# Score matmuls of two heads on the two halves of TensorE's rows, with K stored without zero padding

## The diff under test

K is kept as kT, laid out as qT is, both heads below one another in 128 partitions. A score matmul reads only the 64 partitions of its head from kT and qT, so the product runs over 64 rows of TensorE. The matmuls of the two heads of one row tile are issued in turn: for items 0 to 7 two items (head 0 and head 1) are computed together, after both their slots are free; items 8 to 11 held both heads already. The triangle matmuls follow both heads' scores. ScalarE copies K with one instruction over 128 partitions in place of two over 64. GpSimd no longer sets kz's zeros at the start. The expert stage's th and yv get a buffer of their own, and the ranks of the router are computed one use earlier (RANKS_AT).

```diff
-RANKS_UNIT, RANKS_AT = 3, 6
+RANKS_UNIT, RANKS_AT = 3, 5
...
-        kz = sb("kz", [P, SETS, 2, SEQ])
+        kT = sb("kT", [P, SETS, SEQ])
+        gate_buf = sb("gate_buf", [P, 2, WAYS, INNER])
...
-            pool.wait_ge(zero_row_set, 1)
-            for h in range(2):
-                other = slice((1 - h) * HDIM, (2 - h) * HDIM)
-                nc.gpsimd.memset(kz[other, :, h, :], 0.0).then_inc(zeros, 1)
-                pool.wait_ge(zeros, h + 1)
...
                 src = ps[:, 2 * r * BANK:(2 * r + 2) * BANK]
-                if k == 0:
-                    ins = nc.scalar.activation(qT[:, s, :], src, ACT.Copy)
-                else:
-                    for h in range(2):
-                        d = slice(h * HDIM, (h + 1) * HDIM)
-                        ins = nc.scalar.activation(kz[d, s, h, :], src[d, :], ACT.Copy)
-                ins.then_inc(qk_ready, 1)
+                nc.scalar.activation((qT, kT)[k][:, s, :], src, ACT.Copy).then_inc(qk_ready, 1)
...
-                nc.tensor.matmul(ps[:, at + lo:at + hi], kz[:, s, h, P * i:P * (i + 1)], qT[:, s, P * i + lo:P * i + hi],
+                d = slice(h * HDIM, (h + 1) * HDIM)
+                nc.tensor.matmul(ps[:, at + lo:at + hi], kT[d, s, P * i:P * (i + 1)], qT[d, s, P * i + lo:P * i + hi],
                                  start=True, stop=lo > 0)
...
+                        if use < 2 * BIG and use % 2:
+                            continue
                         wait_slot(u, at, end)
                         slot = slot_of(use, s)
...
-                        for h, i, off in ITEM[use]:
-                            for lo, hi in ((0, min(BANK, width(i))), (BANK, width(i))):
+                        if use < 2 * BIG:
+                            wait_slot(u, at + 1, end)
+                            i = use // 2
+                            both = [(slot, 0, 0), (slot_of(use + 1, s), 1, 0)]
+                        else:
+                            i = ITEM[use][0][1]
+                            both = [(slot, 0, 0), (slot, 1, BANK)]
+                        for lo, hi in ((0, min(BANK, width(i))), (BANK, width(i))):
+                            for to, h, off in both:
                                 if lo < hi:
-                                    scores(slot, h, s, i, off, lo, hi)
-                            ins = triangle(slot, off)
-                        ins.then_inc(scores_ready, 1)
+                                    scores(to, h, s, i, off, lo, hi)
+                        for to, h, off in both:
+                            ins = triangle(to, off)
+                            if use < 2 * BIG or h == 1:
+                                ins.then_inc(scores_ready, 1)
```

More of the change, by code:

```diff
@@ L178, in within @@
             return flat[:, start:end].rearrange(f"p ({names}) -> p {names}", **{f"b{k}": n for k, n in enumerate(shape)}), end
[L181 to L184, removed]
+        xgT, end = within(kT, 0, WAYS, P)
+        hT, end = within(kT, end, WAYS, P)
+        th, yv = gate_buf[:, 0, :, :], gate_buf[:, 1, :, :]
         yo, end = within(qT, 0, WAYS, EMB)
@@ L221, in program @@
         out_done = [sem(f"out_done{r}") for r in range(RING)]
-        consts, zeros, zero_row_set, list_zero, hm_zero = sem("consts"), sem("zeros"), sem("zero_row_set"), sem("list_zero"), sem("hm_zero")
+        consts, zero_row_set, list_zero, hm_zero = sem("consts"), sem("zero_row_set"), sem("list_zero"), sem("hm_zero")
         dve_step, pool_step = sem("dve_step"), sem("pool_step")
@@ L748, in attn_body @@
                             pe.wait_ge(ranks_in, 1)
-                        for h, i, off in ITEM[use]:
-                            for lo, hi in ((0, min(BANK, width(i))), (BANK, width(i))):
-                                if lo < hi:
-                                    scores(slot, h, s, i, off, lo, hi)
-                            ins = triangle(slot, off)
-                        ins.then_inc(scores_ready, 1)
+                        if use < 2 * BIG:
[7 more added lines that the diff above has]
+                            for to, h, off in both:
+                                if lo < hi:
+                                    scores(to, h, s, i, off, lo, hi)
[3 more added lines that the diff above has]
+                                ins.then_inc(scores_ready, 1)
             pe.wait_ge(consts, 2)
-            pe.wait_ge(zeros, 2)
             attn_body(0, True, False)
```

## What the kernel has to compute

```python
Q = jnp.einsum('bse,ned->nbsd', inputs, WQ)
K = jnp.einsum('bse,ned->nbsd', inputs, WK)
scores = jnp.einsum('nbsd,nbSd->nbsS', K, Q) / jnp.sqrt(jnp.float32(d))
scores = jnp.triu(scores)
scores = jnp.where(scores == 0, jnp.finfo(jnp.float32).min, scores)
attn = jax.nn.softmax(scores, axis=-1)
inp_down = jnp.einsum('bse,ned->nbsd', inputs, WV_down)
v_down = jnp.einsum('nbss,nbsd->nbsd', attn, inp_down)
V = jnp.einsum('nbsd,nde->nbse', v_down, WV_up)
delta_e = jnp.mean(V, axis=0)
s = inputs + delta_e                    # inputs is xn
```

## The kernel as it stood

| what | value |
|---|---|
| time, median of 3 runs | 1084.75 us (1080.48 to 1086.9) |
| span of the profiled execution | 1078.0 us |
| TensorE matmul busy | 938.5 us (87%) |
| TensorE weight load busy | 533.0 us (49%) |
| VectorE busy | 920.6 us (85%) |
| ScalarE busy | 664.7 us (62%) |
| GpSimd busy | 530.7 us (49%) |
| mean granted TensorE clock | 0.978 |

### Its profile

The page is one execution under the profiler, slowest core; times in us unless marked ns, Lnnn a source line. Parts: engine busy times, 40 slices in busy tenths (PEclk is TensorE's granted clock), DMA queues, the critical chain, the costliest instruction groups (busy, mean ns, idle before and its releaser), DMA issues.

```text
span 1078.0 us, 17147 instructions
## 1 busy us (share of the span) xinstructions
PE 938.5 (87%) x3777; PEld 533.0 (49%) x3779; DVE 920.6 (85%) x1941; ACT 664.7 (62%) x1511; POOL 530.7 (49%) x650
## 2 busy tenths in 40 slices
PE   4898688889888988888888889889887798799998
PEld 2544344444444444444444444444443676577777
DVE  7599989998998999899989989998999676466665
ACT  3476576767677767676677767676667565322222
POOL 2034328873555666666565566444333500255553
PEclk9899899999999999999999999999999899999999
DMA  9300000000000000000000000000000344211111
GB/s 324 91 1 0 6 0 1 1 6 1 10 15 11 10 10 15 11 10 14 16 16 10 15 11 10 0 25 2 0 1 1 82 132 116 56 48 45 46 46 38
DMA packets 49242, 33.63 MB, mean 31 GB/s; under 512 B 5664, under 2 KB 46624, under 8 KB 48928
## 3 DMA queue, kind: packets, MB, share of 16 engines
q1 hardware_dynamic: 33568, 19.42, 6.1%
q0 software_dynamic: 4096, 8.40, 2.7%
q10 hardware_dynamic: 11520, 5.25, 1.7%
HBM read 16.26 MB, written 16.78 MB: 31 GB/s over the span
## 4 chain that ended last, share of the span: by engine, by line
PE 55%; issue 15%; DVE 9%; ACT 8%; DVEq 0%; POOL 0%; DMA 0%; ACTq 0%; POOLq 0%
PE ps L706 30%; PE ps L826 5%; PE ps L812 5%; DVE masked L952 4%; PE ps L661 4%; ACT ex L588 4%; DVE zero_mark L941 4%; PE ps L772 3%; PE ps L819 2%; ACT kz L533 2%; PE ps L783 2%; PE ps L711 1%; ACT copied_sc L576 1%; PE ps L767 1%; PE ps L778 1%
## 5 line engine op out<-in xcount | busy, mean ns | idle before, releaser
L706 PE MATMUL ps<-qT,kz 128*128 128x512 f32 (+3 forms) x1536 | 584.7, 515 | 87.1 <-DVE nmax L952 70.0
L588 ACT ACTIVATE ex<-masked,nmax 128x512 f32<-128x512 f32 (+7 forms) x512 | 392.8, 768 | 78.0 <-DVE nmax L952 65.3
L706 PEld LDWEIGHTS ps<-qT,kz 128*128 128x128 f32 x1536 | 260.2, 193 | 345.1 <-issue 203.9
L952 DVE CUSTOM_DVE_ANT_0 masked<-ps,zero_mark 128x512 f32<-128x512 f32 (+7 forms) x512 | 369.9, 750 | 6.4 <-DVE zero_mark L941 6.4
L941 DVE TENSOR_SCALAR zero_mark<-ps 128x1024 bf16<-128x1024 f32 (+3 forms) x320 | 299.2, 951 | 45.9 <-PE ps L711 42.1
L441 POOL TENSOR_TENSOR prod<-prod 128x1024 f32<-128x1024 f32 (+2 forms) x192 | 172.6, 899 | 15.1
L434 POOL COPY all_nmax<-nmax 128x16 f32 (+1 forms) x32 | 6.7, 208 | 338.8 <-ACT ex L588 334.9
L436 POOL TENSOR_TENSOR prod<-ex,ident 128x2048 f32<-128x2048 f32 x32 | 145.4, 4544 | 0.0
L711 PE MATMUL ps<-tri_bf,ident_bf 128*128 128x128 bf16 x512 | 113.0, 221 | 0.0
L576 ACT ACTIVATE copied_sc<-ps 128x896 bf16<-128x896 f32 x64 | 51.9, 811 | 96.1 <-PE ps L711 96.1
L533 ACT ACTIVATE kz<-ps 64x1024 f32<-64x1024 f32 x64 | 65.2, 1018 | 57.9 <-PE ps L661 57.5
(11 more groups left out here) (116 smaller groups left out, 813.8 us busy)
## 6 DMA issues: line engine op xcount, KB each, us to landing
routed_dram<-zero_row SPq DMA_DIRECT2D x1, 5120.0 KB, 25.4
xg<-routed_dram SPq DMA_DIRECT2D x80, 64.0 KB, 1.9
expert_out_dram<-qT ACTq DMA_DIRECT2D x80, 64.0 KB, 1.6
x_sb<-x_dram SPq DMA_DIRECT2D x4, 512.0 KB, 5.8
out_dram<-prod SPq DMA_DIRECT2D x32, 64.0 KB, 1.6
gate_up_sb<-gate_up_dram SPq DMA_DIRECT2D x1, 1536.0 KB, 7.0
down_sb<-down_dram SPq DMA_DIRECT2D x1, 1024.0 KB, 9.2
routed_dram<-xs,row_index POOLq DMA_INDIRECT x64, 2.2
```

Source lines behind the costliest of these rows:

```text
L588: ins = nc.scalar.activation(ex[:, s, h * SEQ + P * i:(h + 1) * SEQ], masked[:, n % MASKED, off:off + width(i)], ACT.Exp, bias=nmax[:, s, ...
L706: nc.tensor.matmul(ps[:, at + lo:at + hi], kz[:, s, h, P * i:P * (i + 1)], qT[:, s, P * i + lo:P * i + hi], start=True, stop=lo > 0)
L952: ins = nc.vector.tensor_tensor_reduce(out=masked[:, n % MASKED, off:off + width(i)], in0=ps[:, slot * 2 * BANK + off:slot * 2 * BANK + of ...
```

## Forecast, written ahead of the run

VectorE was taken as the closer limit in attention. Per unit, minus 1.3, minus 2.2, plus 2.0 and plus 0.3 made about minus 1.2 us; times 32, minus 38: 1047 us, range 1010 to 1105.

## Timing with the edit

Run time went up by 9.1%.

The kernel with the change took 1180.96 us (median of 4 runs, 1178.74 to 1182.34) against 1082.62 us before it (4 runs on the same chip): 1.091 times the time, 95% interval 1.087 to 1.095. It is 98 us slower, outside the predicted range.

The account below looks back on a forecast made before the run.

Parts of the forecast that it names:

- VectorE is the closer limit: In attention, TensorE and VectorE both nearly full; VectorE limits more, so only its idle time and slow instructions can be won.
- The heads on the two row halves overlap: Score matmuls on TensorE: both heads' matmuls overlap, so a pair's scores take a little over half of TensorE's time.
- The strongest way to the other side: Halves do not overlap: items 4 and 5 take 3.2 us, other pairs another 1.5; about 1115 us; slower given 0.24 overall.
- VectorE's old waits for scores: VectorE's waits for scores in attention before the change, some 1.3 us a unit, counted as saved in full.
- all other joints: Added time at the unit's joints other than the new wait, put at 0.3 us a unit.
- The mark of the copied scores of item 3 (mark 3): VectorE's 3.23 us mark falls to under 1 us as GpSimd starts 2.5 us earlier; gain near 2.2 us a unit.
- The new wait before mark 4: VectorE waits for both heads of items 4 and 5, which start only after item 2's mask; plus 2.0 us a unit.

## Review

### Why the kernel became slower, and where the prediction failed

**The main cause.** The change computes both heads of a row tile together, and so starts items 4 and 5 only when the later of their two PSUM slots is free, that is when VectorE has masked item 2. VectorE's very next instruction is the mark of item 4. Before the change item 4 was computed while VectorE still marked item 3. Now TensorE idles (4.6 us in one unit), then VectorE idles: its wait at that place went from at most 0.06 to 3.2 us a unit, about 100 us over 32 units, and the kernel from 1082.6 to 1181.0 us. Issuing these two items one after the other again, with all else of the change kept, took 1094.4 us: 87 of the 99 us came back.

**Half clock, in part set off by that idle time.** TensorE's granted clock fell to 0.50 (1.2 GHz) in its idle stretch and stayed there through the following items; its mean went from 0.978 to 0.794. Two useless matmuls put into the gap, with the order left as changed, raised it to 0.904 and took 51 us off (1129.7 us), with VectorE's wait at that place down to 1.9 us a unit. So about half of the loss goes when this one gap is filled, and the other half is mostly the wait as such. Idle time is not the only thing that kept the clock low. With K unpadded and the items issued one head at a time as before the change, the clock read 0.50 for 31 us in which TensorE never idled, and the kernel took 1405 us at the least. With the changed order and K padded, the mean clock was 0.904 and not 0.794. How much of the changed kernel's low clock comes from its matmuls over half of the rows is open.

Point by point:

- *VectorE is the closer limit, and only its idle time and slow instructions can be won.* Right. TensorE's busy time fell by 67 us and the kernel was slower all the same, because VectorE's idle time before marks rose from 46 to 168 us.
- *The heads on the two row halves overlap.* Right. The pair of 1024-column items took 1.99 us, against 3.70 over 128 rows in the same order and at the same clock (1.00). The Trainium skill, "TensorE: Matmul & The Clock Gate", Part 3, "The mechanism", says that matmuls at different row positions of the array overlap; the trace agrees, with these numbers. With K padded again and ScalarE's two copies of it back, the order kept as changed, the kernel took 1278.4 us, so the row halves are worth 97 us in this order. The strongest way to the other side that was named, halves that do not overlap, did not happen; the kernel became slower by another way. That rival was also priced too low: its own terms (3.2 and 1.5 us, less the savings of 1.3 and 2.2) give 1123 us and not 1115, and without overlap the order really took 1278.4, with waits of 4.7 us before mark 4 and 2.6 before mark 6.
- *VectorE's old waits for scores, 1.3 us a unit, go.* Wrong. The 1024-column marks kept 1.0 of 1.3 us, and the wait before mark 6 grew by 1.0 (0.1 to 1.2 us) where 0.3 had been allowed for all other joints. Both pairs start on the release of a slot, and the pair of items 6 and 7 took 2.5 us at half clock.
- *The mark of the copied scores of item 3 (mark 3) gets 2.2 us shorter, since GpSimd starts 2.5 us earlier.* Mostly wrong: it went from 2.62 to 2.02 us on average. The 3.23 us that the forecast started from is one unit; of 21 units six already took 0.8 to 1.2 us. In the median unit GpSimd's long instruction began 2.4 us ahead of the mark, against 1.55 before, so the lead grew by 0.9 us and not 2.5. ScalarE's single K copy did take 1.0 us in place of 2.05, which is all that came: K's projection was no sooner, and the copy waited 2.0 us a unit for it, as before (1.9), behind items 6 to 9, most of them at half clock. In 4 of 19 units GpSimd was further ahead and the mark met its next instruction (2.4 us) and took 2.3 to 2.5 us, as the forecast had warned. The estimate of under 1 us for the mark alone was borne out (0.39 us), though not by its reason: the 0.95 us is the mean of PSUM marks of 256 to 1024 columns, and those of 896 and 1024 took 1.08 and 1.22.
- *The new wait before mark 4 costs 2.0 us a unit.* The mechanism was right and the size was off: 3.2 us. The 2.0 was reckoned at the full clock, and it holds there: 1.9 us a unit in the kernel with the gap filled. That the gap ahead of it (4.6 us in one unit) would drop the clock was left out, though the trace of before had such a drop already, to 0.50 from 505 to 507 us, after 2.2 us in which TensorE idled.

The step that failed is thus the sum, and behind it the clock, which the forecast put at nothing. In us a unit, minus 1.3 (old waits), minus 2.2 (mark 3), plus 2.0 (new wait) and plus 0.3 (other joints) was forecast, and minus 0.4, minus 0.6, plus 3.1 and plus 1.0 came. Both savings depended on TensorE being early, and a TensorE that idles and then works at half clock is not early. The Trainium skill, "TensorEngine Tiling (Array Packing)", section "PSUM Bottleneck", warns that packing speeds up TensorE and leaves the emptying of PSUM as it was; the trace agrees, VectorE's marks from PSUM took 951 ns on average before the change and 952 after.

Of the last 12 us of the kernel with items 4 and 5 apart, its trace accounts for most. Its clock was 0.867. Against the kernel before, VectorE waits 0.9 us a unit more before marks 4 and 5 and 0.7 more before mark 6, and wins back 0.8 on mark 3 and 0.6 in other waits. Before rounding that leaves 0.26 us a unit, some 8 us over 32 units. What stays open is how far that kernel's waits come from the low clock. Nor was an order tried in which the pairs start early, with the slots assigned anew for it.

### What to carry to other kernels

When two pieces of work are joined so that they run together, ask which release each had waited for, and what the consumer does right after the later one: if it is the consumer's own next input, the engines work by turns and the speed of the joined work is lost. A faster TensorE that idles more may fall to half of its clock, so cost a new wait at both levels. Here the row halves paid only for heads that truly ran side by side: one head at a time they took 1405 us or more, against 1082 with padding.

### What the runs showed of the hardware

- With score matmuls over 64 of the 128 rows, issued one head after the other, TensorE stayed at 1.2 GHz while it was busy without a gap: 31.0 of 31.0 us at a granted clock of 0.50. The same order and columns over 128 rows, half of them zeros in the weights, ran at 0.98. The kernel took 1405 to 1492 us against 1082. The other half of the rows held only zero weights in the kernel before, and its clock stayed up all the same; with both halves overlapped the full clock was held for stretches (1.00 from 519 to 529 us in the changed kernel). Projections and triangles over 128 rows stood between the score matmuls in all of them.
- Matmuls whose result nobody used made the changed kernel 51 us faster by filling one gap in each unit (1181.0 to 1129.7 us); it stayed 48 us slower than the kernel before.
- VectorE's mark of 896 columns from the bfloat16 copy took 0.39 us when it began just as GpSimd's long instruction ended, and 2.41 us when it began 2.2 us before that end. In 11 of 19 units it began 2.0 to 2.6 us before that end, and took 2.2 to 2.9 us. In the timeline of the kernel after:

```profile
498.05 4.51 POOL L430 TENSOR_TENSOR prod<-ex,ident 128x2048 f32<-128x2048 f32 x1
...
502.53 0.39 DVE L940 TENSOR_SCALAR zero_mark<-copied_sc 128x896 bf16<-128x896 bf16 x1
```
